# Placing attention operands by on-chip transfers that SyncE begins, in place of copies on ScalarE and VectorE

### What does this kernel compute?

```python
# windows of 8 x 8 = 64 tokens, 4 heads of 8 channels
q, k, v = split(xw @ w_qkv.T + b_qkv)
q = q * 8 ** -0.5
sim = einsum('bhic,bhjc->bhij', q, k) + pos_emb
out = einsum('bhij,bhjc->bhic', softmax(sim), v)
# global half: rfft2 -> change amplitude and phase per channel -> irfft2 -> abs
y = concat([out, global_half]) @ proj_w.T + proj_b
```

### What was edited?

Queries and keys leave PSUM in one copy (`qk`), the high half of the values in another (`vh`); ScalarE first gathers the unit's pixels into token order (`win`). SyncE then begins transfers from SBUF to SBUF for each unit: 12 place `qk` in `ks` and `qm`, four place `vh` in `vt`, and two lay the negative row maxima as rows 96 and 97 of `qm`, where the fp32 matmul takes them in (`pick` and its matmuls go, and so do VectorE's masking and TensorE's transposes of the values). In SyncE's program the two of the maxima stand behind the 12 of queries and keys and behind the image loads of the unit. TensorE forms the scores of unit u+1 between the two weight steps of unit u, and transposes its maxima just ahead of the values' step. The steps of the next image are laid to other units.

```diff
-INPUT_AT = [range(3 * u, min(3 * u + 2, 8)) if u < 3 else range(0) for u in range(UNITS)]
-INPUT_LATE_AT = [range(3 * u + 2, 3 * u + 3) if u < 2 else range(0) for u in range(UNITS)]
-STAT_AT = {3: 0, 4: 1}
-ABS_AT = [{5: range(0, 2), 6: range(2, 4), 7: range(4, 6), 8: range(6, 8)}.get(u, range(0)) for u in range(UNITS)]
+INPUT_AT = [range(2 * u, 2 * u + 2) if u < 4 else range(0) for u in range(UNITS)]
+STAT_AT = {4: 0, 5: 1}
+ABS_AT = [{6: range(0, 2), 7: range(2, 5), 8: range(5, 8)}.get(u, range(0)) for u in range(UNITS)]
 CONV_AT = [range(u - 7, u - 6) if 9 <= u < 15 else range(0) for u in range(UNITS)]
-SMALL = ("pv", "ot", "mt", "vt", "stat")
+SMALL = ("pv", "ot", "mt", "stat")
 MIDDLE = UNITS // 2
 PI_BELOW = 3.1415925
-CLEARS = 9
-LOADS = 85
+CLEARS = 8
+LOADS = 80
+CHAN, KROWS = 96, 98
+VW = 2 + CA
+PVS = PVW + 1
...
-                    load(qm[64:128, r, p, :], d["pos_t"])
-                    load(ks[64:128, r, p, :], d["c_eye2"])
+                    load(qm[CA:CHAN, r, p, :, :].rearrange("p a x -> p (a x)"), d["pos_t"])
+                    load(ks[CA:KROWS, r, p, :, :].rearrange("p a x -> p (a x)"), d["c_keys"])
             assert n[0] == 16 * LOADS, n[0] // 16
-            def image(n):
...
+            def pixels(j, n):
+                if j >= 2:
+                    eng.wait_ge(pe_t1.sem, pe_t1.now(n, j - 1))
+                else:
+                    eng.wait_ge(pe_f1.sem, pe_f1.before(n, 4))
+                for s in range(2):
+                    w0 = s * HALF + 8 * j
+                    dst = piece[:, j % 2, :].rearrange("p (w s c) -> p w s c", w=8, s=2)[:, :, s, :]
+                    eng.dma_start(dst, d["x"][n, :, w0:w0 + 8, :]).then_inc(x_in[j % 2].sem, 16)
+            def place_qk(u, img):
+                r = u % 2
+                eng.wait_ge(act_qk.sem, act_qk.now(img, u + 1))
+                if u >= 2:
+                    eng.sem_inc(sp_gate, 1)
+                    eng.wait_ge(pe_st.sem, pe_st.now(img, 2 * u - 2))
+                for hp in range(2):
                     for s in range(2):
-                        w0 = s * HALF + 8 * j
-                        dst = piece[:, j % 2, :].rearrange("p (w s c) -> p w s c", w=8, s=2)[:, :, s, :]
-                        eng.dma_start(dst, d["x"][n, :, w0:w0 + 8, :]).then_inc(x_in[j % 2].sem, 16)
-            image(0)
-            with eng.Fori(0, B - 1) as i:
-                image(i + 1)
+                        row = s * CA + hp * 16
+                        eng.dma_start(ks[s * 16:s * 16 + 16, r, :, hp, s * TOK:(s + 1) * TOK],
+                                      qk[64 + row:64 + row + 16, :, :]).then_inc(k_in[r].sem, 16)
+                        for h in range(2):
+                            eng.dma_start(qm[s * 16 + h * HC:s * 16 + (h + 1) * HC, r, :, hp, h * TOK:(h + 1) * TOK],
+                                          qk[row + h * HC:row + (h + 1) * HC, :, :]).then_inc(q_in[r][hp].sem, 16)
+            def place_m(u, img):
+                eng.wait_ge(act_mt.sem, act_mt.now(img, u + 1))
+                for s in range(2):
+                    eng.dma_start(qm[CHAN + s:CHAN + s + 1, u % 2, :, :, :].rearrange("p n a x -> p (n a) x"),
+                                  mt[16 * s:16 * s + 16, :]).then_inc(m_in[u % 2].sem, 16)
+            def place_v(u, img):
+                r = u % 2
+                eng.wait_ge(dve_v.sem, dve_v.now(img, u + 1))
+                if u >= 2:
+                    eng.sem_inc(sp_gate, 1)
+                    eng.wait_ge(pe_pv.sem, pe_pv.now(img, 2 * u - 2))
+                for b in range(2):
+                    for s in range(2):
+                        eng.dma_start(vt[s * 64:(s + 1) * 64, r, :, :, s, 1:1 + CA]
+                                      .rearrange("p a (t b) c -> p a t b c", b=2)[:, :, :, b, :],
+                                      vh[b * 64:(b + 1) * 64, r, :, :]
+                                      .rearrange("p a (t s c) -> p a t s c", t=4, s=2)[:, :, :, s, :])\
+                           .then_inc(v_in[r].sem, 16)
+            def program(i, layer1, layer0, slots):
+                n = i + 1
+                if layer0:
+                    pixels(0, n)
+                    pixels(1, n)
+                if layer1:
+                    for u in range(UNITS):
+                        if u >= 1 and u + 1 < UNITS and u != MIDDLE + 1:
+                            place_v(u + 1, i)
+                        if u + 2 < UNITS:
+                            place_qk(u + 2, i)
+                        if layer0:
+                            for j in INPUT_AT[u]:
+                                if j + 2 < 8:
+                                    pixels(j + 2, n)
+                        if u + 1 < UNITS:
+                            place_m(u + 1, i)
+                        if u == MIDDLE:
+                            place_v(u + 2, i)
+                else:
+                    for j in range(2, 8):
+                        pixels(j, n)
+                if layer0:
+                    for u in range(2):
+                        place_qk(u, n)
+                        place_v(u, n)
+                    place_m(0, n)
+            run(eng, program)
...
-                    cols = g2[:, WIN * (u // 2):WIN * (u // 2 + 1), 64 * (u % 2):64 * (u % 2) + 64]
                     eng.wait_ge(*slots.emptied(i, "qkv", u, nxt))
                     p = slots.get("qkv", u, nxt)
-                    nc.tensor.matmul(p[:, 0:512], w_qk[:, :], cols, start=True, stop=True)
-                    nc.tensor.matmul(p[:, 512:1024], w_v[:, :], cols, start=True, stop=True).then_inc(pe_qkv.sem, 1)
+                    eng.wait_ge(act_win.sem, act_win.now(img, u + 1))
+                    nc.tensor.matmul(p[:, 0:512], w_qk[:, :], win, start=True, stop=True)
+                    for t in range(4):
+                        last = nc.tensor.matmul(p[:, 512 + 64 * t:512 + 64 * (t + 1)], win[:, 128 * t:128 * t + 128],
+                                                w_v[:, :], start=True, stop=True)
+                    last.then_inc(pe_qkv.sem, 1)
                 def scores(u, img, nxt):
-                    eng.wait_ge(act_k.sem, act_k.now(img, u + 1))
-                    eng.wait_ge(dve_qm.sem, dve_qm.now(img, u + 1))
+                    for wait in placed((*q_in[u % 2], k_in[u % 2]), img, u):
+                        eng.wait_ge(*wait)
                     for s in range(2):
                         eng.wait_ge(*slots.emptied(i, "sm", 2 * u + s, nxt))
                         p = slots.get("sm", 2 * u + s, nxt)
                         for a in range(4):
                             for hp in range(2):
-                                q_hi = qm[:, u % 2, 4 * s + a, hp * 128:(hp + 1) * 128].bitcast(bf16)[:, 1::2]
-                                k_hi = ks[:, u % 2, 4 * s + a, :].bitcast(bf16)[:, 1::2]
+                                q_hi = qm[0:CHAN, u % 2, 4 * s + a, hp, :].bitcast(bf16)[:, 1::2]
+                                k_hi = ks[0:CHAN, u % 2, 4 * s + a, hp, :].bitcast(bf16)[:, 1::2]
                                 last = nc.tensor.matmul(p[:, (2 * a + hp) * 128:(2 * a + hp + 1) * 128], q_hi, k_hi,
                                                         start=True, stop=True)
                         last.then_inc(pe_sm.sem, 1)
-                def values(u, img, nxt):
...
-                    eng.wait_ge(act_vt.sem, act_vt.now(i, u + 1))
+                    for wait in placed((v_in[u % 2],), i, u):
+                        eng.wait_ge(*wait)
...
-                        o = p[:, a * 256:(a + 1) * 256]
-                        nc.tensor.matmul(o, ks[:, u % 2, 4 * s + a, :], qm[:, u % 2, 4 * s + a, :],
-                                         start=True, stop=False)
                         for hp in range(2):
-                            m = 2 * (2 * (4 * s + a) + hp)
-                            last = nc.tensor.matmul(o[:, hp * 128:(hp + 1) * 128], pick[:, m * TOK:(m + 2) * TOK],
-                                                    mt[:, u % 2, :], start=False, stop=hp == 1)
+                            last = nc.tensor.matmul(p[:, (2 * a + hp) * 128:(2 * a + hp + 1) * 128],
+                                                    ks[0:KROWS, u % 2, 4 * s + a, hp, :],
+                                                    qm[0:KROWS, u % 2, 4 * s + a, hp, :], start=True, stop=True)
                     last.then_inc(pe_st.sem, 1)
                 if layer1:
                     for u in range(UNITS):
-                        eng.wait_ge(act_mt.sem, act_mt.now(i, u + 1))
+                        for wait in placed((m_in[u % 2],), i, u):
+                            eng.wait_ge(*wait)
                         weights(u, 0)
                         if u not in (0, MIDDLE + 1):
                             weigh(u - 1, 1)
+                        if u + 1 < UNITS:
+                            scores(u + 1, i, 0)
+                        if u + 2 < UNITS:
+                            project(u + 2, i, 0)
```

(169 more changed lines are left out.)

135 lines of the change are left out of this document (53 added, 82 removed).

### Where does the old version spend its time?

How to read it: one execution, slowest core, us unless ns; L and a number is a source line. 1 busy time by engine, 2 the same in 40 slices (tenths; PEclk the granted TensorE clock), 3 DMA queues, 4 the chain that set the end, 5 groups by cost and what they waited for, 6 DMA issues and landing times.

```text
span 12127.2 us, 234845 instructions
## 1 busy us (share of the span) xinstructions
PE 10076.8 (83%) x93442; PEld 7659.3 (63%) x93442; DVE 8382.0 (69%) x12233; ACT 7232.8 (60%) x12225; POOL 3142.1 (26%) x1549
## 2 busy tenths in 40 slices
PE   5888888888888888888888888888888888888887
PEld 4666666666666666666666666666666666666666
DVE  5677676676766767767667677676776766767666
ACT  4556665566655666555665556665566655666555
POOL 1222222232222322222222222232222222322223
PEclk9999999999999999999999999999999999999999
DMA  1100111001110011100111100111001110011100
GB/s 37 29 15 15 29 29 29 18 13 29 29 29 21 9 29 29 29 25 5 29 29 29 29 8 22 29 29 29 15 15 29 29 29 16 15 29 29 29 15 15
DMA packets 614470, 287.81 MB, mean 24 GB/s; under 512 B 544656, under 2 KB 547728, under 8 KB 613264
## 3 DMA queue, kind: packets, MB, share of 16 engines
q1 hardware_dynamic: 539536, 136.91, 5.6%
q10 hardware_dynamic: 73728, 134.25, 2.9%
HBM read 136.87 MB, written 134.22 MB: 22 GB/s over the span
## 4 chain that ended last, share of the span: by engine, by line
issue 34%; PE 30%; DVE 16%; ACT 10%; POOL 8%; ACTq 1%; SPq 0%; DVEq 0%; DMA 0%; POOLq 0%
PE large L692 7%; POOL pr L1395 5%; DVE qm L1242 5%; PE large L768 4%; ACT vt L912 3%; PE large L532 3%; DVE bn L1123 2%; PE large L630 2%; PE large L683 2%; PE large L696 2%; ACT pr L967 1%; PE large L553 1%; DVE g L1283 1%; DVE mx L1224 1%; PE large L543 1%
## 5 line engine op out<-in xcount | busy, mean ns | idle before, releaser
L1395 POOL TENSOR_TENSOR pr<-pr 128x1024 bf16<-128x1024 f32 x1024 | 2019.9, 1973 | 6724.1 <-ACT pr L967 6711.3
L692 PE MATMUL large<-qm,ks 128*128 128x256 f32 x8192 | 2733.8, 435 | 87.1 <-issue 87.1
L1242 DVE TENSOR_SCALAR qm<-qs,head 64x512 f32<-64x512 f32 x2048 | 1477.2, 779 | 998.2 <-PE large L696 736.7
L967 ACT ACTIVATE pr<-large 128x1024 f32<-128x1024 f32 x1024 | 1050.4, 1026 | 1503.2 <-PE large L696 1489.7
L692 PEld LDWEIGHTS large<-qm,ks 128*128 128x128 f32 x8192 | 1361.3, 209 | 140.0 <-issue 118.1
L1224 DVE TENSOR_REDUCE mx<-large 128x16 f32<-128x1024 f32 x1024 | 1206.5, 1220 | 311.7 <-PE large L630 297.8
L630 PE MATMUL large<-ks,qm 128*128 128x128 bf16 x8192 | 680.4, 241 | 886.6 <-issue 454.8
L912 ACT ACTIVATE vt<-small 64x128 bf16<-64x128 bf16 x4096 | 1117.1, 273 | 292.1 <-PE small L664 202.7
L696 PEld LDWEIGHTS large<-mt,pick 128*128 128x128 bf16 x8192 | 843.6, 103 | 682.0 <-issue 114.5
L696 PE MATMUL large<-mt,pick 128*128 128x128 bf16 x8192 | 1176.7, 227 | 0.0
L630 PEld LDWEIGHTS large<-ks,qm 128*128 128x128 bf16 x8192 | 571.3, 108 | 941.0 <-issue 845.0
(11 more groups left out here) (137 smaller groups left out, 18938.9 us busy)
## 6 DMA issues: line engine op xcount, KB each, us to landing
gfo<-x SPq DMA_DIRECT2D x512, 256.0 KB, 3.9
out<-planes ACTq DMA_DIRECT2D x512, 256.0 KB, 2.2
qm<-pos_t SPq DMA_DIRECT2D x16, 64.0 KB
ks<-c_eye SPq DMA_DIRECT2D x16, 32.0 KB
xt<-L_conv_W SPq DMA_DIRECT2D x2, 144.0 KB
dft_h<-c_dft_h SPq DMA_DIRECT2D x1, 128.0 KB
inv_h<-c_inv_h SPq DMA_DIRECT2D x1, 128.0 KB
w_p<-proj_t SPq DMA_DIRECT2D x8, 2.0 KB
```

The lines of the kernel that those rows point to most:

```text
L692: nc.tensor.matmul(o, ks[:, u % 2, 4 * s + a, :], qm[:, u % 2, 4 * s + a, :], start=True, stop=False)
L967: act(pr[:, s, :, :], slots.get("st", 2 * u + s)[:, :].rearrange("p (a n) -> p a n", a=4), ACT.Exp)\
L1242: last = v.tensor_scalar(qm[0:64, u % 2, :, h * TOK:(h + 1) * TOK], q, head[:, h:h + 1], None, ALU.mult)
L1395: eng.tensor_tensor(w.bitcast(bf16)[:, 0::2], w, w.bitcast(bf16)[:, 1::2], ALU.subtract)\
```

### What were the times without the change?

| what | value |
|---|---|
| time, median of 3 runs | 12122.53 us (12120.55 to 12124.58) |
| span of the profiled execution | 12127.2 us |
| PE busy | 10076.8 us (83%) |
| DVE busy | 8382.0 us (69%) |
| ACT busy | 7232.8 us (60%) |
| POOL busy | 3142.1 us (26%) |
| DMA queue q1, packets and share of 16 engines | 539536, 5.6% |
| image load, issue to landing (median) | 3.9 us |
| output store, issue to landing (median) | 2.2 us |
| head masking of the queries, DVE L1242 | 1477.2 us |
| value copies, ACT L912 | 1117.1 us |
| key copies, ACT L897 | 699.4 us |
| row maxima's matmul, PE L696 | 1176.7 us |
| values' matmul, PE L664 (1024 steps) | 982.5 us |
| scores for the maxima, PE L630 (512 units) | 680.4 us |
| PE L630 waiting, ended by "issue" | 454.8 us |
| PE L650 waiting for ACT `vt` L912 | 376.7 us |
| PE L630 waiting for DVE `vs` L1233 | 344.3 us |

### What was predicted before the run?

SyncE's issuing was to bound the attention units: fourteen units of 2.9 us more and image loads give 47 us per image, less 12 at seams; 35 us for 31 passes is 1,085 us. Predicted 13,150 us, range 12,550 to 13,900.

### Did it help?

Slower: a run takes 24.0% more time than it did.

The changed kernel takes 15035.51 us (median of 4 runs, 15026.9 to 15057.24) against 12122.08 us before (4 runs beside it): ratio 1.2405, 95% interval 1.2388 to 1.2423. It is 24% slower. For one of the 31 passes of the loop that is 2913 / 31 = 94 us more.

What follows compares the result with a forecast made beforehand.

Steps and rivals of the forecast that it cites:

- Slower, and by SyncE's queue: Attention units: SyncE's issuing becomes the bound, one chain per unit; 13,150 us, 84% chance of slower.
- 12 us per image saved at the seams: Seams between units and Fourier steps: 12 us per image taken off, as less copying is left there.
- 6.6 us for the 12 issues: SyncE, each unit: beginning the 12 query and key transfers takes about 6.6 us, at 0.46 to 0.60 us per transfer.
- Little goes on TensorE, and each half of the weights stays at 2.4 us: TensorE's fp32 weight steps: four weight loads before and after, so each half stays at 2.4 us.
- 9.3 us for TensorE's steps: TensorE after the maxima land: weights 2.4, values 1.0, scores 1.3, projection 2.2, weights 2.4, 9.3 us in all.
- 19.1 us for a plain unit, 21.3 with image loads: Unit length by the chain: 19.1 us, against 16.2 before; four image loads add 2.2 us in the first three units.
- 47 were forecast: Loss per image before the seam saving: fourteen units of 2.9 us more, and the image loads, give 47 us.
- The rival of the forecast: Issues hide behind convolution and values, chain 15.5 us, freed engines give 3 to 4%: 11,700 us; faster had 13%.

### Why was the prediction right in direction and too low?

The main cause of the 24% is SyncE's issuing, as one chain with TensorE's steps. Each transfer costs SyncE about 0.72 us to begin, and 12 of them, 8.64 us, stand between the last read of a unit's operands and the row maxima that the next unit waits for; TensorE stands still for 8.09 us of each plain unit until these have landed. Shown: with the maxima's transfers begun by ScalarE instead, and all else the same, the kernel took 13,350 us, 1,685 less than the 15,036 of the change; with 8 of the 12 query and key transfers begun it took 13,894 us, 1,142 less, although TensorE did the same work. About a fifth of the loss, 19 of 93 us per image, lies in the seam between two images, and SyncE explains a smaller part of that: with half of the query and key transfers gone and the maxima begun by ScalarE, the seam fell by 5.5 us.

- **Slower, and by SyncE's queue: right.** The forecast was 13,150 us (12,550 to 13,900) by the chain of 12 issues, two for the maxima, their landing and TensorE's steps. The trace after shows this chain piece by piece. But the measured loss is 2,913 us, and the forecast had about 1,000.
- **12 us per image saved at the seams, because less copying is left: the step that failed most.** They grew by 19.2 us, so this term alone was 31 us off per image, 970 us of the 1,885 that the forecast was short of. About half of the growth, 9.9 us, lies in the stretch of the output projection: the changed kernel projects the next image's units 0 and 1 inside it, and TensorE waits 5.2 us there for a copy that the change added, ScalarE's gather into token order. Unit 14 took 15.8 us against 11.2. SyncE's chain of 16 transfers for the next image's unit 1 is 15.2 us long, but held ScalarE up for 2.1 us. With 8 of the 12 transfers begun the seam was 115.2 us against 116.0, with 6 of them and the maxima early 110.5; before the change it was 96.8. The forecast reckoned with less copying in all, and not with a new copy that TensorE waits for. That the moved projections and the gather make the growth is read from the trace; no run took them away.
- **6.6 us for the 12 issues: too low.** It came from setup loads of 0.46 to 0.60 us. The transfers within SBUF took 0.72 us each, 8.64 us. With an eighth of their data they still took 0.66 us each, so this is nearly all fixed cost.
- **Little goes on TensorE, and each half of the weights stays at 2.4 us: priced too high.** The number of weight loads is the same, and the forecast priced the step by it; at full clock the next work followed 1.84 us after the start of such a half. With constants multiplied during the waits, which held the clock up, TensorE's own work came to 9,375 us against 10,077 before.
- **9.3 us for TensorE's steps: right as a sum (9.34 us), by luck.** The forecast took every step at the full clock. Four of the five were quicker than in the sum, but the first, behind the wait, ran at a granted clock of 0.50 and took 3.78 us. With TensorE kept busy during the waits it took 2.05 us, the plain unit 18.6 us and the kernel 14,540 us, 495 less. The forecast left out that a wait also slows what comes after it.
- **19.1 us for a plain unit, 21.3 with image loads: 20.5 and 25.6 to 28.6 measured.** With image loads the four issues take about 2.9 us, the two of the maxima 1.7 and their landing 2.9 to 3.9 us instead of 1.9. From unit 0 to 8 the image lost 55.4 us and from 9 to 14 another 19.5, 74 with the middle, where 47 were forecast.

The rival of the forecast was that issues are quick enough to hide behind other work, which gives 11,700 us. They aren't: even with the maxima off its queue and early the kernel took 13,349 us, and the scores waited 676 us for queries. Taking half of the 12 issues out of that kernel gave 703 us and ended this wait. In "DMA: Bandwidth & Descriptors", section "Issuing engines are not separate DMA queues", the Trainium skill says that starting DMAs on several engines saves only the time to initiate them, which it calls usually small relative to the DMA itself. The first half agrees: begun by ScalarE the maxima landed in 2.0 us, not sooner than the 1.9 from SyncE, and it was issue time that was saved. The second agrees for one transfer, 0.72 us of issue against a landing of about 2, but not for the 12 in a row: their issues add up to 8.64 us, and their landings overlap.

What stays open: with half of the query and key issues and early maxima the kernel is still 4.3% slower than before, 527 us. By the marks of one image most of it is the seam (110.5 us against 96.8); units 0 to 8 take as long as before the change (129.8 against 129.3), so the shorter lead of scores and maxima, one unit instead of two, costs no more there than the change gives back. Whether it makes the 5.3 us more of units 9 to 14 is not shown: no run gave the lead back. In that run part of the query rows stayed zero, so it measures what the transfers cost and not a usable kernel.

### What carries over to other kernels?

Count the transfers that one queue must begin between the last read of an operand and its next use, multiply by the issue time that this kind of transfer shows in a trace, and lay that chain beside the turn's length; the bytes may hardly matter (an eighth of them gave back 415 of 2,913 us here). A transfer that everybody waits for should not stand behind a dozen that nobody needs yet, but moving it helps only until the next operand of the same queue is the late one. When a change makes TensorE wait, price the first steps after the wait at the lower clock. Price the seams by themselves, with every copy that the change adds, before taking anything off for copies that go.

### What did the runs show of the hardware?

- Beginning a transfer within SBUF took SyncE 0.6 to 0.8 us, and hardly less with an eighth of the data (0.66 against 0.72 in the mean); the landing was 1.9 to 2.1 us for maxima and keys, and 2.9 to 3.9 us for the maxima right behind image loads.
- Waits of TensorE of 2 to 3 us in every unit were followed by a step at half speed (3.78 us against 2.00), with ScalarE beginning the transfers as with SyncE; small matmuls of constants during the wait, with 0.83 us idle left, brought the step back to 2.05 us.
- Taking 3,246 us of work off VectorE and ScalarE together bought nothing here, since neither was what the plain units waited for.
